# Decoder block on one core: the keys' transposed parts made by a DMA transpose instead of TensorE, in 47 unrolled tiles of 128 keys

## The chip, the cores and the metric

The kernel runs on one core of a Trainium2 chip. The metric is the device time of one execution in microseconds (us). Three executions of the kernel before took 2935.99, 2941.21 and 2945.96 us; the median is 2941.21 us. The engines are TensorE (PE, with its weight loads shown apart as PEld), VectorE (DVE), ScalarE (ACT), GpSimd (POOL) and SyncE (SP), which here issues every DMA.

## The reference

One decoder layer is computed for x of 16 x 112 rows with 512 columns, and a context of 16 x 375 = 6000 rows with 512 columns. It has three parts, each followed by a layer norm: a sparse self attention, a cross attention on the context, and a gated feed forward with ternary weights. The change lies in what the cross attention does first with the context, the keys and values:

```python
kv = (cond @ Wkv + bkv).reshape(1, -1, 2, H, hd)      # 6000 context rows, H = 16 heads of 32
k, v = (kv[:, :, 0], kv[:, :, 1])
...
k = _fq_sym(k, axis=-1)     # per key and head: s = max|k|/127, round(k/s)*s
v = _fq_sym(v, axis=2)      # per column: one scale over all 6000 keys
attn = jnp.einsum('bhqd,bhkd->bhqk', q, k)            # every query sees all 6000 keys
```

## The kernel before, in words

The kernel runs six stages, one after the other, each with its own program for every engine and a barrier behind it: the sparse attention, the queries' projection, **the key stage** (`project_keys`, from L732), the cross attention, the output projection and the feed forward. The change is in the key stage alone, and in the buffers that are loaded for it ahead of time.

The key stage goes over the 6000 context rows in 48 tiles of 125 keys; two tiles are a pair (a chunk of 250 keys, for which one DMA brings the context, already transposed in memory, into one half of `ctxT`). For one tile:

- TensorE multiplies the context with the weights for the keys (`ps_k`) and for the values (`ps_v`), four f32 products of 512 columns each (L849). Each f32 product shows as two matmuls in the trace, so there are eight for the keys and eight for the values.
- VectorE adds the biases (`kf` L922, `vf` L927), quantises the keys head by head (L929 to L935), keeps the running maximum of the values (L934, L936) and writes the quantised keys `kd` (L939).
- ScalarE and GpSimd cut `kd` into three bf16 parts that add up to it: ScalarE writes the high part (L878, semaphore `h`), GpSimd subtracts it (L826, `r2`), ScalarE writes the middle part of the rest (L881, `m`), GpSimd subtracts (L832, `r3`), ScalarE writes the low part (L884, `l`). The parts of four tiles have buffers (`part`, R = 4). The three steps of one tile are spread over three steps of the loop: in step j ScalarE writes the high part of tile j, the middle part of j-1 and the low part of j-2.
- TensorE turns the three parts of tile j-3: twelve transposes of 125 x 128 into `ps_T` (L858). ScalarE copies them into `kTs` (L895, two copies a tile).
- SyncE's queue holds in this order, for each pair: load the context two pairs ahead (L786, after TensorE has used that half), store the values of both tiles (L791), store the keys of an earlier pair (L798, four DMAs, to `k_parts_T` in HBM).

The first four tiles are written out; then a loop (`Fori`) of eleven turns with four tiles each runs on every engine; steps after the loop finish the last three transposes. Behind the tiles, GpSimd reduces the values' maximum over the partitions (L836) and VectorE makes the scales (L952 to L954). The cross attention begins when all stores have landed: it loads `k_parts_T` into `kT` (L1060).

The cross attention has DMA transposes of its own on SyncE's queue: of the 47 blocks of 128 x 128 softmax values of a step, it turns blocks 15 to 23 (nine) with one DMA and blocks 24 to 46 (23) with another (L1042, `FLIGHTS` in L979), each out of `e` into `et`. They are the nearest rows to what the change adds.

Of the kernel before, what the change touches and what calls it, by code (L numbers as in the profile page):

```python
# [7 lines left out]
ALU = mybir.AluOpType  # L8
# [25 lines left out]
KT = 125  # L34
NKT = KEYS // KT
# [670 lines left out]

CH = 2 * KT


def context_source(a, ch):  # L710

    return a["ctxT"].rearrange("(c p) n -> p c n", p=P)[:, :, ds(ch * CH, CH)]
# [9 lines left out]
def key_inputs(nc, ctx, a):  # L722

    wkv, bk, bv = (ctx.enter_context(nc.sbuf_tensor("p3_" + n, shape, F32)) for n, shape in (
        ("wkv", [P, DC, 2 * D]), ("bk", [KT, D]), ("bv", [KT, D])))
    return (wkv, bk, bv), [
        (wkv[:], a["Wkv"].rearrange("(c p) n -> p c n", p=P)),
        (bk[:], row_of(a["bkv"][0:D], KT)), (bv[:], row_of(a["bkv"][D:2 * D], KT)),
    ], ctx.enter_context(nc.semaphore("p3_s_in"))


def project_keys(nc, a, inputs, context, svr, rv, identb, kT_dram, v_dram):  # L732


    with ExitStack() as ctx:
# [12 lines left out]
        kf, kn = sb("kf", [KT, H, HD]), sb("kn", [KT, H, HD])  # L748
        am, sk, rk = sb("am", [KT, H]), sb("sk", [KT, H]), sb("rk", [KT, H])
        kd = sb("kd", [KT, R, D])  # L750
        kd2 = sb("kd2", [KT, 2, D])
        kd3 = sb("kd3", [KT, 2, D])
        part = sb("part", [KT, R, 3, D], BF16)
        kTs = sb("kTs", [P, 2, DC * 3, CH], BF16)
        vf = sb("vf", [KT, R, D])
        vmax, vall = sb("vmax", [P, D]), sb("vall", [P, D])
        ps_k, ps_v = pb("ps_k", [KT, 2, D]), pb("ps_v", [KT, 2, D])
        ps_T = pb("ps_T", [P, 2, 16, P], BF16)
        s = {n: sem("s_" + n) for n in ("k v kf vf kd h m l r2 r3 T ev kst chain vmax vmz vr chain2").split()}
        s_kst = [s["kst"], sem("s_kst1")]  # L760
        s_vst = [sem(f"s_vst_{i}") for i in range(R)]
        LOADED = 16 * len(loads)
        NCH = NKT // 2
        LAG = 3

        def steps(eng, step):

            for j in range(R):
                step(j, j)
            with eng.Fori(1, NKT // R) as k:  # L770
                for r in range(R):
                    step(k * R + r, r)
            for j in range(NKT, NKT + LAG):
                step(j, j % R)

        def has(j, lag):

            return not (isinstance(j, int) and (j < lag or j - lag >= NKT))
# [4 lines left out]
        def _(sp):  # L783
            def load(ch, half):
                sp.wait_ge(s["v"], 2 * (ch - 1))
                sp.dma_start(ctxT[:, half, :, :], context_source(a, ch)).then_inc(s_ctx[half], 16)  # L786

            def store_v(ch, half):
                for sub in range(2):
                    sp.wait_ge(s["vf"], 2 * ch + sub + 1)  # L790
                    sp.dma_start(v_dram[ds((2 * ch + sub) * KT, KT), :], vf[:, 2 * half + sub, :])\  # L791
                      .then_inc(s_vst[2 * half + sub], 16)

            def store_k(ch, half):
                sp.wait_ge(s["ev"], 2 * (ch + 1))
                dst = kT_dram.rearrange("a (c p) n -> p c a n", p=P)
# [12 lines left out]
            for half in range(2):  # L809
                store_v(NCH - 2 + half, half)  # L810
                store_k(NCH - 4 + half, half)
            for half in range(2):
                store_k(NCH - 2 + half, half)
            for half in range(2):
                sp.wait_ge(s_kst[half], 16 * DC * NCH // 2)
            for r in range(R):
                sp.wait_ge(s_vst[r], 16 * NKT // R)

        @block.gpsimd
        def _(pool):  # L820
            def step(j, r):
                if has(j, 0):
# [5 lines left out]
                if has(j, 1):  # L828
# [3 lines left out]
                    pool.tensor_tensor(kd3[:, (r - 1) % 2, :], kd2[:, (r - 1) % 2, :], part[:, (r - 1) % R, 1, :],  # L832
                                       ALU.subtract).then_inc(s["r3"], 1)
            steps(pool, step)
            pool.wait_ge(s["vmax"], NKT)
# [3 lines left out]
        def _(pe):  # L839
            pe.wait_ge(s_in, LOADED)  # L840

            def step(j, r):
                if has(j, 0):
                    half, sub = r // 2, r % 2
                    pe.wait_ge(s_ctx[half], 16 * (j // R + 1) if isinstance(j, int) else 16 * (quotient[0] + 1))
                    for w, (ps, done, used) in enumerate(((ps_k, s["k"], s["kf"]), (ps_v, s["v"], s["vf"]))):
                        later(pe, used, j - 1)
                        for c in range(DC):
# [881 lines left out]
```

## Time and profile before

| | |
|---|---|
| median of three executions | 2941.21 us |
| the profiled execution | 2924.81 us |
| its span, first to last instruction | 2923.0 us |
| stages up to the key stage | 586.9 us |
| key stage, to the cross attention's first load | 407.9 us |
| cross attention | 1590.2 us |
| output projection and feed forward | 338.0 us |
| busy over the whole span | PE 82%, DVE 83%, ACT 74%, POOL 22% |

The shares are means over stages with different limits. In the key stage PE is busy for 373.5 of 407.9 us, DVE for 266.3, ACT for 146.9 and POOL for 111.0, and the 16 DMA engines for 39% of it. The granted clock is given as a share of TensorE's full 2.4 GHz.

### The profile page before, as it was taken

How to read it: one execution, taken by the hardware profiler on the slowest of the kernel's cores; microseconds unless marked ns; L12 is line 12 of the kernel's file. 1: busy time of each engine (PE TensorE's matmuls, PEld its weight loads, DVE VectorE, ACT ScalarE, POOL GpSimd, SP SyncE). 2: the span in 40 equal slices, each digit the busy share in tenths (PEclk: the TensorE clock that was granted, in tenths of full speed). 3: DMA queues.
4: the chain of work that ended last, by engine and by line, in shares of the span. 5: the costliest groups of instructions: out<-in, count | busy, mean ns of one | idle time of the engine just before them, and what ended most of it. 6: DMA issues, size and time to landing. Idle time of an engine off the chain costs nothing. (4 is left out here: it accounts for less than half of the span.)

```text
span 2923.0 us, 61085 instructions
## 1 busy us (share of the span) xinstructions
PE 2396.5 (82%) x22169; PEld 1357.8 (46%) x22176; DVE 2427.2 (83%) x5332; ACT 2170.2 (74%) x2764; POOL 640.8 (22%) x1514
## 2 busy tenths in 40 slices
PE   5888886899999578888888888788888888866997
PEld 2333332444444245555555555555555555533775
DVE  5898897766666599999999999999999999956334
ACT  5888882223333399999999999999999999955432
POOL 0000000022222333333333333332333233200000
PEclk9999996899999699999998999999989998987999
DMA  6000000123434599999999999999989999960001
GB/s 192 3 3 3 3 2 2 71 80 101 122 103 119 99 170 179 174 178 185 172 170 170 184 172 176 180 184 176 168 169 183 172 167 171 191 185 16 1 0 50
DMA packets 1114605, 354.18 MB, mean 121 GB/s; under 512 B 1074906, under 2 KB 1088970, under 8 KB 1114340
## 3 DMA queue, kind: packets, MB, share of 16 engines
q1 hardware_dynamic: 1114340, 350.69, 63.0%
q8 instruction: 161, 2.64, 0.4%
q14 instruction: 104, 0.85, 0.1%
HBM read 75.03 MB, written 39.90 MB: 39 GB/s over the span
## 5 line engine op out<-in xcount | busy, mean ns | idle before, releaser
L1275 DVE TENSOR_SCALAR_CACHE_REDUCE p_sc<-p_ps_s 128x1000 f32<-128x1000 f32 x1344 | 1515.6, 1195 | 51.8 <-PE p_ps_s L1177 44.8
L1252 ACT ACTIVATE p_e<-p_sc,p_bias,q_scales 128x3072 uint16<-128x3072 f32 x448 | 1291.0, 2882 | 81.9 <-POOL p_bias L1129 78.3
L1177 PE MATMUL p_ps_s<-p_kT,p_qs 96*128 96x500 bf16 x2688 | 857.0, 403 | 305.4 <-DVE p_sc L1275 285.4
L1205 PEld LDWEIGHTS p_ps_o<-p_vh,p_et 128*128 128x128 f16 (+1 forms) x10528 | 472.7, 98 | 348.5 <-issue 61.3
L1205 PE MATMUL p_ps_o<-p_vh,p_et 128*128 128x32 f16 (+1 forms) x10528 | 476.6, 178 | 9.0 <-ACT p_et L1236 4.7
L1177 PEld LDWEIGHTS p_ps_s<-p_kT,p_qs 96*128 96x128 bf16 x2688 | 163.6, 100 | 434.3 <-DVE p_sc L1275 382.3
L1188 PE MATMUL p_ps_t<-identb,p_e 128*128 128x128 bf16 x3360 | 284.2, 231 | 4.4 <-ACT p_et L1236 4.4
L826 POOL TENSOR_TENSOR p_kd<-p_kd,p_part 125x512 f32<-125x512 f32 x48 | 55.6, 1158 | 870.5 <-ACT p_part L878 870.5
L532 PE MATMUL p_ps_u<-p_pair,p_w 128*64 128x448 f32 x896 | 221.1, 580 | 22.5 <-DVE p_pair L347 17.8
L347 DVE TENSOR_SCALAR p_pair<-p_hn,p_hb 128x112 f32<-128x112 f32 x1120 | 219.9, 270 | 0.5 <-PE p_ps_u L532 0.5
L878 ACT ACTIVATE p_part<-p_kd 125x512 bf16<-125x512 f32 x48 | 30.2, 630 | 254.9 <-DVE p_kd L939 254.9
L1188 PEld LDWEIGHTS p_ps_t<-identb,p_e 128*128 128x128 bf16 x3360 | 211.1, 103 | 5.6 <-ACT p_e L1252 4.5
L1236 ACT ACTIVATE p_et<-p_ps_t 128x960 int32<-128x960 int32 x224 | 212.3, 948 | 0.0
L416 ACT ACTIVATE p_pair<-p_hn,p_hb 128x112 f32<-128x112 f32 x672 | 208.0, 386 | 0.0
L429 ACT ACTIVATE p_u<-p_ps_u,p_b 128x448 f32<-128x448 f32 x224 | 141.8, 634 | 71.7 <-PE p_ps_u L532 71.6
L849 PE MATMUL p_ps_k<-p_wkv,p_ctxT 128*125 128x512 f32 x384 | 177.9, 607 | 3.8 <-PEq L591 3.8
L1123 POOL TENSOR_SCALAR p_high<-p_top 128x1 f32<-128x1 f32 x224 | 83.6, 373 | 418.8 <-DVE p_sc L1275 371.7
L849 PE MATMUL p_ps_v<-p_wkv,p_ctxT 128*125 128x512 f32 x384 | 172.6, 592 | 0.0
L1123 POOL TENSOR_SCALAR p_high<-p_high,p_top 128x1 f32<-128x1 f32 x224 | 81.3, 363 | 398.9 <-DVE p_sc L1275 398.6
L1614 DVE TENSOR_TENSOR p_hid<-p_ps,p_sig 128x256 f32<-128x256 f32 x77 | 32.5, 422 | 121.7 <-ACT p_sig L1587 121.7
L927 DVE TENSOR_TENSOR p_vf<-p_ps_v,p_bv 125x512 f32<-125x512 f32 x48 | 33.2, 691 | 110.1 <-PE p_ps_v L849 110.1
L1587 ACT ACTIVATE p_sig<-p_ps 128x256 f32<-128x256 f32 x77 | 29.6, 385 | 117.7 <-PE p_ps L1543 117.7
(179 smaller groups left out, 2832.0 us busy)
## 6 DMA issues: line engine op xcount, KB each, us to landing
k_parts_T<-p_kTs SPq DMA_DIRECT2D x96, 187.5 KB, 5.8
p_kT<-k_parts_T SPq DMA_DIRECT2D x96, 187.5 KB, 3.2
p_ctxT<-in_ctxT SPq DMA_DIRECT2D x24, 500.0 KB, 4.1
v_rows<-p_vf SPq DMA_DIRECT2D x48, 250.0 KB
p_vf<-v_rows SPq DMA_DIRECT2D x48, 192.0 KB, 3.3
p_et<-p_e SPq DMA_TRANSPOSE x448, 5.3
p_qs<-q_ints_T SPq DMA_DIRECT2D x48, 112.0 KB, 2.6
p_xa<-in_x SPq DMA_DIRECT2D x4, 896.0 KB, 9.1
```

Source lines behind the costliest of these rows:

```text
L347: ins = dve.tensor_scalar(pair[:, g % RING, r * S:(r + 1) * S], hn[:, par, :], hb[:, par, i:i + 1], 0.0, ALU.add, ALU.max)
L416: ins = act.activation(pair[:, g % RING, r * S:(r + 1) * S], hn[:, par, :], ACT.Relu, bias=hb[:, par, i:i + 1])
L429: act.activation(u[:, g % RING, :], ps_u[:, g % 2, 0:GI // 2 * S], ACT.Relu, bias=b2[:, 0:1]).then_inc(s_u, 1)
L532: ins = pe.matmul(ps_u[side * F2:(side + 1) * F2, g % 2, 0:half], w2[:], pair[:, g % RING, side * half:(side + 1) * half], start=True, sto ...
L849: ins = pe.matmul(ps[:, r % 2, :], ctxT[:, half, c, sub * KT:(sub + 1) * KT], wkv[:, c, w * D:(w + 1) * D], start=(c == 0), stop=(c == DC ...
L1123: pool.tensor_scalar(high[:, par, i:i + 1], src, top[:, par, at:at + 1], top[:, par, at + 1:at + 2], ALU.max, ALU.max).then_inc(s["top"], 1)
L1177: ins = pe.matmul(ps_s[:, g % 2, b, 0:MW], qs[:, h % 2, t * P:(t + 1) * P], kT[:, h % 2, g * GW + b * MW:g * GW + (b + 1) * MW], start=Tru ...
L1188: ins = pe.transpose(ps_t[:, i, at:at + P], e[:, par, j * P:(j + 1) * P].bitcast(BF16), identb[:])
L1205: ins = pe.matmul(ps_o[:, h % 2, t * HD:(t + 1) * HD], et[0:rows, par, j, :].bitcast(FP16), vh[0:rows, h % 2, j * HD:(j + 1) * HD], start= ...
L1236: act.activation(et[:, par, 0:EDGES[NT], :].rearrange("p j q -> p (j q)").bitcast(I32), ps_t[:].rearrange("p b n -> p (b n)")[:, 0:EDGES[N ...
L1252: act.activation(e[:, par, lo:hi], sc[:, par, lo:hi], ACT.Exp, bias=bias[:, par:par + 1], scale=sq[:].rearrange("p h t -> p (h t)")[:, ds( ...
L1275: dve.tensor_scalar(sc[:, par, g * GW:(g + 1) * GW].rearrange("p (b n) -> p b n", b=GB), ps_s[:, g % 2, :, 0:MW], 1.0, None, ALU.mult, ALU ...
```

## The change

The tiles get 128 keys: 46 full ones and a last one of 112 keys, in 24 pairs. The loops are gone: every engine's program lists all tiles. TensorE's twelve transposes a tile, their buffer `ps_T` and ScalarE's copies into `kTs` go; in their place SyncE issues one DMA transpose a tile (`turn`), which reads the tile's three parts (128 x 1536 bf16) and writes the twelve turned blocks into `kTs`. ScalarE's write of the high part into a `part` buffer now waits for the turn of the tile four before; a turn waits for the low part of its tile (`l`) and for the stores of the keys that used its half of `kTs`. In `kTs` the twelve blocks of a tile lie 256 columns apart, since two tiles share a half.

```diff
-CH = 2 * KT
+CH = 2 * P
...
+        part = sb("part", [P, R, 3, D], BF16)
+        kTs = sb("kTs", [P, 2, 3 * DC, CH], BF16)
...
-        ps_T = pb("ps_T", [P, 2, 16, P], BF16)
...
+        s_turn = [sem(f"s_turn{i}") for i in range(R)]
...
-            def load(ch, half):
+            def load(ch):
+                width = min((ch + 1) * CH, KEYS) - ch * CH
                 sp.wait_ge(s["v"], 2 * (ch - 1))
-                sp.dma_start(ctxT[:, half, :, :], context_source(a, ch)).then_inc(s_ctx[half], 16)
...
+                sp.dma_start(ctxT[:, ch % 2, :, 0:width], context_source(a, ch)).then_inc(s_ctx[ch % 2], 16)
...
+            def store_v(j):
+                sp.wait_ge(s["vf"], j + 1)
+                sp.dma_start(v_dram[j * P:j * P + rows(j), :], vf[0:rows(j), j % R, :]).then_inc(s_vst[j % R], 16)
...
+            def turn(j):
+                ch, sub = j // 2, j % 2
+                sp.wait_ge(s["l"], j + 1)
+                if ch >= 2:
+                    sp.wait_ge(s_kst[ch % 2], 16 * DC * (ch // 2))
+                sp.dma_start_transpose(kTs[:, ch % 2, :, sub * P:(sub + 1) * P],
+                                       part[:, j % R, :, :].rearrange("p n d -> p (n d)")).then_inc(s_turn[j % R], 16)
+
+            def store_k(ch):
+                width = min((ch + 1) * CH, KEYS) - ch * CH
+                for j in range(2 * ch, min(2 * ch + 2, TILES)):
+                    sp.wait_ge(s_turn[j % R], 16 * (j // R + 1))
+                dst = kT_dram.rearrange("n (c p) k -> p n c k", p=P)
                 for c in range(DC):
-                    sp.dma_start(dst[:, c, :, ds(ch * CH, CH)], kTs[:, half, c * 3:(c + 1) * 3, :])\
-                      .then_inc(s_kst[half], 16)
-
-            for ch in range(2):
-                load(ch + 2, ch)
-                store_v(ch, ch)
-            with sp.Fori(1, NCH // 2 - 1) as k:
-                for half in range(2):
-                    load(2 * k + 2 + half, half)
-                    store_v(2 * k + half, half)
-                    store_k(2 * k - 2 + half, half)
+                    sp.dma_start(dst[:, :, c, ch * CH:ch * CH + width],
+                                 kTs[:, ch % 2].rearrange("p (n c) k -> p n c k", n=3)[:, :, c, 0:width])\
+                      .then_inc(s_kst[ch % 2], 16)
+
+            for j in range(TILES + 4):
+                if j % 2 == 0 and j // 2 + 1 >= 2 and j // 2 + 1 < NCH:
+                    load(j // 2 + 1)
+                if j % 2 == 0 and 4 <= j and j // 2 - 2 < NCH:
+                    store_k(j // 2 - 2)
+                if j < TILES:
+                    store_v(j)
+                if 2 <= j and j - 2 < TILES:
+                    turn(j - 2)
+            for ch in range((TILES + 3) // 2 - 1, NCH):
+                store_k(ch)
...
+            for j in range(TILES):
+                ch, sub, n = j // 2, j % 2, rows(j)
+                pe.wait_ge(s_ctx[ch % 2], 16 * (ch // 2 + 1))
+                for w, (ps, done, used) in enumerate(((ps_k, s["k"], s["kf"]), (ps_v, s["v"], s["vf"]))):
+                    later(pe, used, j - 1)
                     for c in range(DC):
-                        for n in range(3):
-                            ins = pe.transpose(ps_T[:, (c * 3 + n) // 8, (c * 3 + n) % 8, 0:KT],
-                                               part[:, o, n, c * P:(c + 1) * P], identb[0:KT, 0:KT])
-                    ins.then_inc(s["T"], 1)
...
+                        ins = pe.matmul(ps[0:n, j % 2, :], ctxT[:, ch % 2, c, sub * P:sub * P + n],
+                                        wkv[:, c, w * D:(w + 1) * D], start=(c == 0), stop=(c == DC - 1))
+                    ins.then_inc(done, 1)
...
+            for j in range(TILES + 2):
+                if j < TILES:
                     act.wait_ge(s["kd"], j + 1)
-                    later(act, s["T"], j - R + 1)
-                    act.activation(part[:, r, 0, :], kd[:, r, :], ACT.Copy).then_inc(s["h"], 1)
-                if has(j, 1):
+                    if j >= R:
+                        act.wait_ge(s_turn[j % R], 16 * (j // R))
+                    act.activation(part[:, j % R, 0, :], kd[:, j % R, :], ACT.Copy).then_inc(s["h"], 1)
...
-                    o = (r - LAG) % R
-                    act.wait_ge(s["T"], j - LAG + 1)
...
-                    for b, n in ((0, 8), (1, 4)):
-                        ins = act.activation(kTs[:, o // 2, b * 8:b * 8 + n, (o % 2) * KT:(o % 2 + 1) * KT],
-                                             ps_T[:, b, 0:n, 0:KT], ACT.Copy)
-                    ins.then_inc(s["ev"], 1)
```

SyncE's queue in the loop before, for one pair of tiles, from the load of the context to the first of the four stores of the keys (`v`, `vf` and `ev` are TensorE's values, VectorE's values and ScalarE's copies):

```order
L786 ISA [waits p3_s_v]
L786 DMA p_ctxT<-in_ctxT 128x4x250
L790 ISA
L791 ISA [waits p3_s_vf]
L791 DMA v_rows<-p_vf 125x512
L790 REGISTER_ALU
L791 ISA [waits p3_s_vf]
L791 DMA v_rows<-p_vf 125x512
L795 ISA
L798 ISA [waits p3_s_ev]
L798 DMA k_parts_T<-p_kTs 128x3x250
```

SyncE's queue now, for one pair in the steady part (`l` is the low part, `turn` a turn's landing, `kst` the landing of the keys' stores):

```order
L771 DMA p_ctxT<-in_ctxT 128x4x256 [waits p3_s_v]
L791 DMA k_parts_T<-p_kTs 128x3x256 [waits p3_s_turn3,p3_s_turn2]
L791 DMA k_parts_T<-p_kTs 128x3x256 x3
L775 DMA v_rows<-p_vf 128x512 [waits p3_s_vf]
L782 DMA_TRANSPOSE p_kTs<-p_part 128x12x128 [waits p3_s_kst0,p3_s_l]
L775 DMA v_rows<-p_vf 128x512 [waits p3_s_vf]
L782 DMA_TRANSPOSE p_kTs<-p_part 128x12x128 [waits p3_s_kst0,p3_s_l]
```

The load of the context now stands directly behind the second turn of the pair before, and the stores of the keys behind the load wait for that same turn to land.

The end of SyncE's queue in the stage now (before, the last two pairs' stores of the keys stand there, with no turn between them):

```order
L791 DMA k_parts_T<-p_kTs 128x3x256 [waits p3_s_turn3,p3_s_turn2]
L791 DMA k_parts_T<-p_kTs 128x3x256 x3
L775 DMA v_rows<-p_vf 112x512 [waits p3_s_vf]
L782 DMA_TRANSPOSE p_kTs<-p_part 128x12x128 [waits p3_s_kst0,p3_s_l] x2
L791 DMA k_parts_T<-p_kTs 128x3x256 [waits p3_s_turn1,p3_s_turn0]
L791 DMA k_parts_T<-p_kTs 128x3x256 x3
L782 DMA_TRANSPOSE p_kTs<-p_part 128x12x128 [waits p3_s_kst1,p3_s_l]
L791 DMA k_parts_T<-p_kTs 128x3x112 [waits p3_s_turn2]
L791 DMA k_parts_T<-p_kTs 128x3x112 x3
```

The last tile's turn stands behind the stores of the pair before it, and its own stores behind its landing.

TensorE's program before, the last tile of the loop and what follows it up to the cross attention's products:

```order
L849 MATMUL p_ps_k<-p_wkv,p_ctxT 125x512 x4
L849 MATMUL p_ps_v<-p_wkv,p_ctxT 125x512 x4
L858 MATMUL p_ps_T<-identb,p_part 128x125 x12
L865 REGISTER_ALU
L865 COMPARE_AND_BRANCH
L858 MATMUL p_ps_T<-identb,p_part 128x125 x36
L735 UNCONDITIONAL_BRANCH
```

and now, the last two tiles and the branch out of the stage:

```order
L840 MATMUL p_ps_k<-p_wkv,p_ctxT 128x512 x4
L840 MATMUL p_ps_v<-p_wkv,p_ctxT 128x512 x4
L840 MATMUL p_ps_k<-p_wkv,p_ctxT 112x512 x4
L840 MATMUL p_ps_v<-p_wkv,p_ctxT 112x512 x4
L732 UNCONDITIONAL_BRANCH
```

Nothing is left on TensorE in this stage but the products.

## Rows read from the trace of the kernel before

**Rows 1.** Busy time by stretch of the key stage (us, and instructions).
```profile
core 0: us, PE busy (x) PEld busy (x) DVE busy (x) ACT busy (x) POOL busy (x), PEclk, DMA share, GB/s
596.70:610.50 13.80, 13.80 (x33) 6.03 (x33) 10.87 (x21) 1.78 (x3) 2.31 (x3) 1.00 0.22 68
596.70:970.80 374.10, 358.66 (x1280) 166.44 (x1279) 255.83 (x470) 136.69 (x226) 105.15 (x93) 1.00 0.39 105
763.40:770.00 6.60, 6.60 (x20) 2.88 (x19) 3.64 (x6) 3.04 (x5) 2.27 (x2) 1.00 0.78 237
970.80:994.80 24.00, 5.07 (x49) 4.23 (x48) 9.30 (x13) 10.16 (x17) 5.89 (x7) 0.58 0.51 107
```

**Rows 2.** Waits in the key stage: total us, times, longest.
```profile
DVE p_vf L927 <- PE p_ps_v L849: 110.1, 48, 2.8
```

**Rows 3.** Timeline of PE in the loop: start us, us, instruction.
```profile
762.25 0.82 PE L858 MATMUL p_ps_T<-identb,p_part 125*128 125x125 bf16 x12 [0.86 <-ACT p_kTs L895]
762.91 3.65 PE L849 MATMUL p_ps_k<-p_wkv,p_ctxT 128*125 128x512 f32 x8
766.40 3.60 PE L849 MATMUL p_ps_v<-p_wkv,p_ctxT 128*125 128x512 f32 x8
```

**Rows 4.** Line 927, all of it; then its first and third on the timeline.
```profile
L927 DVE TENSOR_TENSOR p_vf<-p_ps_v,p_bv x48: 690/691/693, 596.7 to 970.8; 125x512 f32<-125x512 f32 x48
...
596.72 0.69 DVE L927 TENSOR_TENSOR p_vf<-p_ps_v,p_bv 125x512 f32<-125x512 f32 x1 [2.64 <-PE p_ps_v L849]
...
610.46 0.69 DVE L927 TENSOR_TENSOR p_vf<-p_ps_v,p_bv 125x512 f32<-125x512 f32 x1 [1.25 <-PE p_ps_v L849]
```

**Rows 5.** Timeline from the values' bias to the low part.
```profile
770.03 0.69 DVE L927 TENSOR_TENSOR p_vf<-p_ps_v,p_bv 125x512 f32<-125x512 f32 x1 [2.74 <-PE p_ps_v L849]
...
775.08 0.63 ACT L878 ACTIVATE p_part<-p_kd 125x512 bf16<-125x512 f32 x1 [5.55 <-DVE p_kd L939]
...
776.14 0.61 ACT L884 ACTIVATE p_part<-p_kd 125x512 bf16<-125x512 f32 x1
```

**Rows 6.** SyncE's queue in one pair (issue us); landing times of L786, then L798.
```profile
761.58 0.41 SPq L786 DMA_DIRECT2D p_ctxT<-in_ctxT  x1
762.27 0.84 SPq L791 DMA_DIRECT2D v_rows<-p_vf  x2
763.41 4.32 SPq L798 DMA_DIRECT2D k_parts_T<-p_kTs  x4
...
DMA to landing us min/median/max: 3.9/4.1/4.4
...
DMA to landing us min/median/max: 2.4/5.8/8.3
```

**Rows 7.** Cross attention's DMA transposes: nine blocks, 23 blocks, all 448.
```profile
L1042 SPq DMA_TRANSPOSE p_et<-p_e x1: 1422/1422/1422, 1016.4 to 1016.4; - x1
DMA to landing us min/median/max: 3.3/3.3/3.3
...
L1042 SPq DMA_TRANSPOSE p_et<-p_e x1: 3469/3469/3469, 1019.2 to 1019.2; - x1
DMA to landing us min/median/max: 5.3/5.3/5.3
...
L1042 SPq DMA_TRANSPOSE p_et<-p_e x448: 1242/3218/4630, 1016.4 to 2578.6; - x150
...
DMA to landing us min/median/max: 3.2/5.3/7.9
```

**Rows 8.** The stage's end: GpSimd's subtraction, the last scale, the next stage's loads.
```profile
L826 POOL TENSOR_TENSOR p_kd<-p_kd,p_part x48: 1154/1158/1164, 602.5 to 976.6; 125x512 f32<-125x512 f32 x48
...
992.42 0.43 DVE L954 TENSOR_SCALAR v_scales<-v_scales 128x512 f32<-128x512 f32 x1
...
994.81 3.43 SPq L1060 DMA_DIRECT2D p_kT<-k_parts_T  x6
```

More of the change, by code:

```diff
@@ L747, in project_keys, with rows @@
         ctxT, s_ctx = context[0][0], [of_half[2] for of_half in context]
[L748 to L755, printed above, removed]
-        vmax, vall = sb("vmax", [P, D]), sb("vall", [P, D])
-        ps_k, ps_v = pb("ps_k", [KT, 2, D]), pb("ps_v", [KT, 2, D])
-        ps_T = pb("ps_T", [P, 2, 16, P], BF16)
-        s = {n: sem("s_" + n) for n in ("k v kf vf kd h m l r2 r3 T ev kst chain vmax vmz vr chain2").split()}
-        s_kst = [s["kst"], sem("s_kst1")]
-        s_vst = [sem(f"s_vst_{i}") for i in range(R)]
-        LOADED = 16 * len(loads)
[L763 to L778, printed above, removed]
+        kf, kn = sb("kf", [P, H, HD]), sb("kn", [P, H, HD])
+        am, sk, rk = sb("am", [P, H]), sb("sk", [P, H]), sb("rk", [P, H])
+        kd, kd2, kd3 = sb("kd", [P, R, D]), sb("kd2", [P, 2, D]), sb("kd3", [P, 2, D])
+        part = sb("part", [P, R, 3, D], BF16)
+        kTs = sb("kTs", [P, 2, 3 * DC, CH], BF16)
+        vf = sb("vf", [P, R, D])
+        vmax, vall = sb("vmax", [P, D]), sb("vall", [P, D])
+        ps_k, ps_v = pb("ps_k", [P, 2, D]), pb("ps_v", [P, 2, D])
+        s = {n: sem("s_" + n) for n in "k v kf vf kd h m l r2 r3 chain vmax vmz vr chain2".split()}
+        s_turn = [sem(f"s_turn{i}") for i in range(R)]
+        s_kst = [sem(f"s_kst{i}") for i in range(2)]
+        s_vst = [sem(f"s_vst{i}") for i in range(R)]
+        LOADED = 16 * len(loads)
+        NCH = -(-TILES // 2)
+        def rows(j):
+            return P if j < TILES - 1 else REST
         block = ctx.enter_context(nc.Block())
@@ L816, in _ @@
             for r in range(R):
-                sp.wait_ge(s_vst[r], 16 * NKT // R)
+                sp.wait_ge(s_vst[r], 16 * len(range(r, TILES, R)))
         @block.gpsimd
         def _(pool):
-            def step(j, r):
-                if has(j, 0):
+            for j in range(TILES + 1):
+                r = j % R
+                if j < TILES:
                     pool.wait_ge(s["h"], j + 1)
@@ L827, in step @@
                         .then_inc(s["r2"], 1)
[L828 removed]
+                if j >= 1:
+                    q = (j - 1) % R
                     pool.wait_ge(s["m"], j)
@@ L840, in _ @@
             pe.wait_ge(s_in, LOADED)
[L842 to L848, printed above, removed]
-                            ins = pe.matmul(ps[:, r % 2, :], ctxT[:, half, c, sub * KT:(sub + 1) * KT],
-                                            wkv[:, c, w * D:(w + 1) * D], start=(c == 0), stop=(c == DC - 1))
-                        ins.then_inc(done, 1)
-                if has(j, LAG):
-                    o = (r - LAG) % R
-                    pe.wait_ge(s["l"], j - LAG + 1)
-                    later(pe, s["ev"], j - LAG)
-                    for c in range(DC):
-                        for n in range(3):
-                            ins = pe.transpose(ps_T[:, (c * 3 + n) // 8, (c * 3 + n) % 8, 0:KT],
-                                               part[:, o, n, c * P:(c + 1) * P], identb[0:KT, 0:KT])
-                    ins.then_inc(s["T"], 1)
@@ L899, in _ @@
-            quotient = [0]
-            for j in range(R):
-                step(j, j)
-            for j in range(R, 2 * R):
-                step(j, j % R)
-            with act.Fori(2, NKT // R) as k:
-                quotient[0] = k
-                for r in range(R):
-                    step(k * R + r, r)
-            for j in range(NKT, NKT + LAG):
-                step(j, j % R)
+                    act.activation(part[:, (j - 2) % R, 2, :], kd3[:, (j - 2) % 2, :], ACT.Copy).then_inc(s["l"], 1)
```

88 lines of the change are left out of this document (23 added, 65 removed).

## The prediction

> **What bounds the kernel now.** I split the key stage by time first, then asked who waits, then went through one tile. In the loop TensorE is busy for 358.66 of 374.1 us; VectorE has 255.83, ScalarE 136.69, GpSimd 105.15, and the DMA engines 39% [rows 1]. The one large wait that matters is VectorE's on the values' product, 110.1 us in 48 waits [rows 2]: VectorE comes round early and TensorE is late, every time. So TensorE sets the pace here. One tile on it is twelve transposes (0.82 us to the next matmul), then 3.65 us for the keys and 3.60 for the values, with some waits on ScalarE's copies, as the 0.86 us before the transposes [rows 3]. The first tiles have no transposes yet: from the first values' bias to the third are 610.46 - 596.72 = 13.74 us, 6.87 a tile [rows 4], with TensorE busy for all of it and its clock at 1.00, which is 2.4 GHz [rows 1]. Over all 48 tiles the same line goes from 596.7 to 970.8, 374.1 us in 47 steps, 7.96 a tile [rows 4]. The difference, 1.09 us a tile, is the transposes and the waits that come with them.
>
> **What goes.** The transposes, the waits on ScalarE's copies, the loop's branches, and one tile of 48. A weight of 128 columns in place of 125 streams the same 512 columns through TensorE, and the other engines' instructions keep their length per partition, so I cost the three keys more at nothing; what hides them is that a matmul's time here is that of its 512 columns. If TensorE stays the bound, the new tiles follow at the 6.87 us of the first ones: 46 steps x 6.87 = 316.0 us in place of 374.1, a gain of 58.1 us. (47 x 1.09 = 51.2 of it are transposes and waits, 6.87 the tile less.) VectorE is next: 255.83 / 47 = 5.44 us a tile of work [rows 1], so it has 1.4 us to spare; ScalarE loses its copies and falls below that. TensorE's clock has no reason to fall: it was at 1.00 while TensorE was busy without a gap [rows 1].
>
> **What comes: the turn.** The key stage of before has no DMA transpose; the nearest rows are the cross attention's. Nine blocks took 1.42 us to issue and landed 3.3 us after the issue began; 23 blocks took 3.47 and 5.3 [rows 7]. That is (3.47 - 1.42) / 14 = 0.146 us a block. Twelve blocks: 1.42 + 3 x 0.146 = 1.86 us to issue, 3.3 + 3 x (5.3 - 3.3) / 14 = 3.7 us to land. The bounds are those of all 448: 1.24 to 4.63 us to issue, 3.2 to 7.9 to land, which hold flights of 23 blocks behind a full DMA queue. I take 1.86 and 3.7, since the two single flights bracket the size and the DMA engines are free at that moment of the pair. As for room: 0.39 x 374.1 = 146 us of DMA time, and 47 x 12 x 0.146 = 82 more, in 316 us make 72%.
>
> The cross attention's turned blocks lie one behind the other, the key stage's 256 columns apart. The Trainium skill (DMA: Bandwidth & Descriptors, Latency and other measured facts) gives DMA transposes 261 GB/s where the middle dimension is not contiguous, against 350 to 400 where it is. Here a contiguous block of 32 KiB at 0.146 us makes 224 GB/s [rows 7], so the trace is below both of the page's figures. If the page's ratio, about 0.7, came on top, a turn would take 2.6 us, 0.75 more; the next paragraph has 0.9 us of slack for it, so by the page the time would be the same within a few us.
>
> **The wait that it adds: the context's load.** SyncE issues in order, and the load for the pair that starts with tile j+2 stands behind the turn of tile j-3. That turn waits for the low part of j-3, which ScalarE writes in the step of tile j-1. I count from the moment V at which the values of tile j-1 are ready on TensorE. From the values' bias to the end of the low part: 776.14 + 0.61 - 770.03 = 6.72 us [rows 5]; with 0.1 for the wake-up, the turn is issued at V + 6.8, the load at V + 8.75, and it lands 4.1 us later [rows 6], at V + 12.85. Meanwhile TensorE has two tiles to multiply and wants the load at V + 13.74. It fits, with 0.9 us to spare. Before, the same load was free of the chain: it stood ahead of the stores and waited for TensorE's values alone.
>
> **SyncE's round** for one pair: the turn of j-3 lands (3.7 us, the load's issue within it), four stores of keys (4.32), two of values (0.84 for two), the other turn's issue (1.86), and some 0.6 of wake-ups: 11.3 us in 13.74. ScalarE's new wait: the turn of tile j-4 is issued at the latest behind the four stores, some 8.6 us after TensorE's values of j-2, and lands 4 to 6 us later; ScalarE writes that buffer again 13.74 + 5.05 = 18.8 us after them (5.05 is 775.08 - 770.03 [rows 5]). At least 4 us to spare, so nothing is added there.
>
> **The tail.** From the last values' bias to the next stage's first load are 994.8 - 970.8 = 24.0 us before [rows 4, 8]. Now, from the last tile's values: the turn of tile 43 lands at 3.7, four stores to 8.0, the values' store and two turns to 12.2, the second landing at 14; four stores to 18.3; the last tile's turn lands at about 22.2; its four stores, 3 x 1.08 until the last is issued and 2.4 at the least until it has landed [rows 6], to 27.8; and the step to the next stage, from the end of the last scale at 992.42 + 0.43 to 994.81, 2.0 [rows 8], to 29.7 or 29.8. The last tile's low part is ready earlier, at 5.7 + 3 x 1.16 + 0.6 = 9.8 (GpSimd's subtractions, [rows 8]). So the tail costs 5.7 us more; at best nothing more, at worst, with the long landings, some 10.
>
> **The sum** against the profiled execution: 2924.81 - 58.1 + 5.7 = 2872.4 us. The median of the runs shown is 16.4 us above that execution; the change takes nothing from that difference, so the prediction for the median is 2941.2 - 52.4 = 2888.8, say 2889 us.
>
> **Rivals.**
> 1. *The load comes late.* The 0.9 us of slack rests on a turn of 1.86 us. With the median issue of the 448 (3.22) the load lands 0.8 us late by the same working, with the longest (4.63) and a landing of 4.4 it lands 2.2 us late. The two halves of the context's buffer each go through this loop once in two pairs, so a pair loses half of that: 0.4 to 1.1 us, over 22 loads 9 to 24 us. That gives 2898 to 2913 us. For it: the turn's data go through the same DMA engines directly ahead of the load's. Against it: at that moment the stores of the keys, at 78% of the DMA engines [rows 1], have been issued for five us.
> 2. *SyncE's round becomes the bound, and the kernel gets slower.* The gain is used up when a pair takes 13.74 + 52.4 / 23 = 16.0 us. With the longest landing of the cross attention (7.9), the stores as they are (4.32 + 0.84) and a second turn that is held up behind the stores' data for 4.63, the round is 17.7 us, and the time 2889 + 23 x (17.7 - 13.74) = 2980 us. For it: the stores wait for a landing, not for an issue, and an issue in a full queue does take so long (the four stores take 4.32 us together [rows 6]). Against it: both numbers are of 23 blocks, and of a stage in which turns follow each other without a pause.
>    The Trainium skill (VectorE: DVE Perf Modes, The three transpose paths) puts one 128 x 128 bf16 transpose at 1309 ns by DMA and 390 by TensorE. If that held block by block, a turn would take 15.7 us and a pair 31.4, and this rival would stand at some 3300 us; but 23 blocks landed in 5.3 us [rows 7], 0.23 us each, so it gets no chance of its own beyond this rival's.
> 3. *The change gains too little to be seen:* SyncE's round or the loads take back all but a few us, a pair at 15.6 to 16.0 us: 2932 to 2941. There is no mechanism for just this; it is what lies between 1 and 2.
>
> **How the numbers follow.** The forecast has 0.62; its own range is 2880 (a tail no longer than before, and the runs' own spread of 5 us) to 2897. The late load has 0.24, the middle 0.06, the slower case 0.08. The range takes in the forecast and the late load: 2879 to 2916, which leaves out the middle, the slower case and a little of either end. About 0.3% (9 us) is what a measurement of this kernel tells from no change; faster is the forecast and the late load, 0.86; same 0.06; slower 0.08.
>
> **What would show it.** In the trace after: the tiles at 6.87 us each, TensorE busy without gaps from the first tile to the last and the last values' bias near 913 us; turns of about 1.9 us issue and 3.7 landing; the context's loads landing before TensorE asks, with no wait of a product on a DMA; 29 to 30 us from the last values' bias to the next stage's load. The prediction is wrong if TensorE waits for the context in every pair (rival 1 gives its size by the wait), if SyncE waits more for turns than for TensorE and ScalarE (rival 2), if VectorE's or ScalarE's chain lengthens, or if the other stages move.

## The result, and the profile after

The changed kernel takes 2863.94 us (median of 4 runs, 2862.88 to 2865.39) against 2938.6 us of the kernel before (4 runs on the same chip, 2929.23 to 2945.96): a ratio of 0.9748, 95% interval 0.9718 to 0.9778. The profiled execution of after took 2862.88 us, with a span of 2861.1. The gain between the medians is 74.7 us; between the two profiled executions it is 2924.81 - 2862.88 = 61.9. The forecast had 52.4 for both.

First the stretches of the kernel after: busy time (us, and instructions) by engine, granted clock, DMA share, GB/s. The first is from the first values' bias to the last, which answers to [rows 1, 4]; the second is the tail up to the next stage's first load [rows 8]; the third is the whole stage from its first product; the last is everything behind it.

```profile
core 0: us, PE busy (x) PEld busy (x) DVE busy (x) ACT busy (x) POOL busy (x), PEclk, DMA share, GB/s
600.10:915.90 315.80, 315.78 (x736) 139.19 (x734) 249.26 (x460) 75.19 (x135) 102.24 (x90) 1.00 0.75 180
915.90:939.80 23.90, 0.00 (x0) 0.00 (x0) 9.30 (x13) 4.18 (x7) 6.55 (x8) 0.59 0.73 156
590.10:939.80 349.70, 325.78 (x752) 143.58 (x752) 259.77 (x475) 79.36 (x142) 108.79 (x97) 0.96 0.72 173
939.80:2861.10 1921.30, 1555.01 (x18340) 998.43 (x18340) 1686.47 (x3061) 1638.40 (x1435) 526.51 (x1411) 0.93 0.85 152
```

The last two stretches in the profile of before, with the same columns:

```profile
586.90:994.80 407.90, 373.53 (x1344) 174.95 (x1344) 266.30 (x485) 146.85 (x241) 111.04 (x99) 0.97 0.39 103
994.80:2923.00 1928.20, 1559.08 (x18333) 1001.31 (x18340) 1687.46 (x3061) 1638.65 (x1435) 529.58 (x1411) 0.92 0.84 151
```

TensorE is busy for 315.78 of 315.80 us at a clock of 1.00: no gap is left in 46 steps of 6.865 us. The stage is 407.9 - 349.7 = 58.2 us shorter, and the tail, 23.9 us, is as long as before. Behind the stage the work is the same (18340 weight loads in both), and the stretch is 6.9 us shorter at a slightly higher clock. Ahead of the stage after is 3.2 us longer (590.1 against 586.9), so 3.7 of the 61.9 us lie outside the stage.

The values' bias of after, all of it, and the waits in the loop (total us, times, longest):

```profile
L873 DVE TENSOR_TENSOR p_vf<-p_ps_v,p_bv x47: 693/693/693, 600.1 to 915.9; 128x512 f32<-128x512 f32 x46, 112x512 f32<-112x512 f32 x1
...
DVE p_vf L873 <- PE p_ps_v L840: 58.5, 46, 2.6
PEld p_ps_k L840 <- DMA p_ctxT<-in_ctxT: 1.0, 3, 0.5
```

VectorE still waits for TensorE at every tile, half as long as in [rows 2]. The weight loads wait for the context three times, 1.0 us in all. SyncE's queue around one pair (issue us), then the landing times of L782 (the turns), L771 (the context) and L791 (the keys' stores):

```profile
792.21 1.43 SPq L782 DMA_TRANSPOSE p_kTs<-p_part  x1
793.68 0.88 SPq L771 DMA_DIRECT2D p_ctxT<-in_ctxT  x1
795.98 2.22 SPq L791 DMA_DIRECT2D k_parts_T<-p_kTs  x4
798.24 0.64 SPq L775 DMA_DIRECT2D v_rows<-p_vf  x1
799.08 1.62 SPq L782 DMA_TRANSPOSE p_kTs<-p_part  x1
800.74 1.23 SPq L775 DMA_DIRECT2D v_rows<-p_vf  x1
...
L782 SPq DMA_TRANSPOSE p_kTs<-p_part x47: 1280/1487/2615, 620.5 to 931.1; - x47
DMA to landing us min/median/max: 3.7/4.1/5.1
...
L771 SPq DMA_DIRECT2D p_ctxT<-in_ctxT x22: 427/880/1032, 608.0 to 903.6; - x22
DMA to landing us min/median/max: 3.1/4.2/4.7
...
L791 SPq DMA_DIRECT2D k_parts_T<-p_kTs x96: 365/490/1057, 631.3 to 936.7; - x96
DMA to landing us min/median/max: 1.8/3.0/3.9
```

and TensorE at the same moment:

```profile
792.12 3.60 PE L840 MATMUL p_ps_k<-p_wkv,p_ctxT 128*128 128x512 f32 x8
795.55 3.60 PE L840 MATMUL p_ps_v<-p_wkv,p_ctxT 128*128 128x512 f32 x8
798.99 3.60 PE L840 MATMUL p_ps_k<-p_wkv,p_ctxT 128*128 128x512 f32 x8
```

The load issued at 793.68 lands, at the median of 4.2, at 797.9; TensorE wants it at 799.0. So about 1.1 us is to spare in the usual pair; the three short waits above are of pairs that had less. Against [rows 6] the four stores of the keys take 2.22 us to issue in place of 4.32 and land in 3.0 us in place of 5.8. The tail on SyncE's queue and VectorE:

```profile
915.92 0.69 DVE L873 TENSOR_TENSOR p_vf<-p_ps_v,p_bv 112x512 f32<-112x512 f32 x1 [1.24 <-PE p_ps_v L840]
919.53 2.02 SPq L791 DMA_DIRECT2D k_parts_T<-p_kTs  x4
...
922.67 4.21 SPq L782 DMA_TRANSPOSE p_kTs<-p_part  x2
928.97 2.03 SPq L791 DMA_DIRECT2D k_parts_T<-p_kTs  x4
931.09 1.44 SPq L782 DMA_TRANSPOSE p_kTs<-p_part  x1
935.21 1.99 SPq L791 DMA_DIRECT2D k_parts_T<-p_kTs  x4
...
939.77 2.66 SPq L997 DMA_DIRECT2D p_kT<-k_parts_T  x6
```

### The profile page after: what moved, and what is told of

Same layout as the page of the kernel before. It is cut to its first block and busy times, and to the rows that moved or that the text cites. A ratio compares the mean times of both kernels' runs of the same rounds, so it can differ in the third digit from the quotient of the medians.

```text
span 2861.1 us, 58858 instructions
## 1 busy us (share of the span) xinstructions
PE 2349.0 (82%) x21584; PEld 1324.8 (46%) x21584; DVE 2420.1 (85%) x5322; ACT 2102.7 (73%) x2665; POOL 635.5 (22%) x1512
## 5 line engine op out<-in xcount | busy, mean ns | idle before, releaser
L819 POOL TENSOR_TENSOR p_kd<-p_kd,p_part 128x512 f32<-128x512 f32 x47 | 54.3, 1154 | 817.8 <-ACT p_part L851 817.8
L851 ACT ACTIVATE p_part<-p_kd 128x512 bf16<-128x512 f32 x47 | 29.6, 630 | 258.9 <-DVE p_kd L884 258.9
L840 PE MATMUL p_ps_k<-p_wkv,p_ctxT 128*128 128x512 f32 (+1 forms) x376 | 171.9, 600 | 3.8 <-PEq L589 3.8
L840 PE MATMUL p_ps_v<-p_wkv,p_ctxT 128*128 128x512 f32 (+1 forms) x376 | 169.0, 592 | 0.0
L840 PEld LDWEIGHTS p_ps_k<-p_wkv,p_ctxT 128*128 128x128 f32 (+1 forms) x376 | 72.3, 193 | 95.3 <-issue 94.3
```

The source lines that it names most:

```text
L840: ins = pe.matmul(ps[0:n, j % 2, :], ctxT[:, ch % 2, c, sub * P:sub * P + n], wkv[:, c, w * D:(w + 1) * D], start=(c == 0), stop=(c == DC ...
```

## The experiments

The theory: the stage follows TensorE's pace, and the transposes with their waits were 1.09 us a tile of it. The rivals: the loops' branches were a good part of it; or the gain is SyncE's, and the same queue will soon be the bound. Two questions came with the result: why the tail cost nothing, and where the rest of the gain lies.

**Both kernels again.** `c_before` and `c_before_2` are the kernel before, `c_after` and `c_after_2` the changed kernel; the four ran on three chips between them.

> The kernel before once more, for a second profile. Its median lies 14 to 16 us above its first profiled execution (2924.81), the changed kernel's only 1 us. If the difference is in the stages that the change doesn't touch (theory): the key stage again takes 408 us from its first matmul to the next stage's first load, and a longer run is longer in the sparse attention or the cross attention. If it is in the key stage (rival): that stage takes 410 to 425 us in a run of 2938 us.

> A third profile of the kernel before. Within the runs of one kernel the time goes with the mean granted clock of the whole span (before: 0.919 at 2941 us, 0.930 at 2926 to 2933). Theory (the part of the gain beyond the key stage, some 10 to 14 us in the medians, is the granted clock in stages that the change doesn't touch): again 408 us for the key stage, and the longer the run the lower its clock outside that stage. Rival: the key stage itself differs by more than 2 us between profiles.

> The changed kernel again, on the same chip as the two parts: 2863 us, ratio 0.975; a key stage of 350 us to the next stage's first load, 6.87 us a tile. Of the 52 us forecast and 62 to 75 measured, this gives the size beside before on one chip.

> The changed kernel once more beside these, on their chip. The runs of before at a clock of 0.930 are at 2930 us on two chips, those of the changed kernel at 2865: theory, 58 us of it in the key stage, whatever the chip (349 us to the next stage's first load), the rest with the granted clock in the other stages; ratio 0.975 to 0.978. Rival: a key stage that differs by more than 2 us.

The ratios of after were 0.975 (0.9727 to 0.9773; 2868.25 us) and 0.9737 (0.9703 to 0.9771; 2861.11 us). The one run each of before took 2929.79 and 2933.26 us. The key stage took 408.1 and 408.0 us in before, and 349.2 and 349.6 in after: 58.2 to 58.9 us between any two profiles. Behind it, before has 1927.5 and 1931.7 us, after 1927.6 and 1924.5: this part moves by some us from run to run of the same kernel, and the key stage doesn't. Ahead of it, before has 592.4 and 591.8 us, where the first profile of before had 586.9; after has 589.6 and 588.7, and 590.1 in its first profile.

Much of the rest of the gain goes with the granted clock. Over the runs made beside these experiments (43 of before, on three chips) and those of after (15, with the four above) before has 2935.6 us at a mean clock of 0.9255, after 2863.8 at 0.9300. Within each kernel a run with a clock higher by 0.001 is 1.4 us (before) or 1.6 us (after) shorter. At the same clock, 0.930, with five runs each, the means are 2929.0 and 2865.3, 63.7 us apart. So of the 71.8 us between the means, some 58 is the key stage's, about 8 goes with the clock, and some 5 has no row. That runs at a higher clock are shorter is seen; that the clock is the cause of these 8 us is argued from it and not shown by a run. Why after is granted more clock outside the stage was not found; the span's mean is also over another mix of stretches, since the stage that shrank is one with a high clock.

**Only the loops written out.** `e2_unrolled_125` is before without its loops:

```diff
-            with pe.Fori(1, NKT // R) as k:
-                quotient[0] = k
-                for r in range(R):
-                    step(k * R + r, r)
+            for j in range(R, NKT):
+                step(j, j % R)
```

and so on each engine.

> The kernel before with its loops written out, nothing else changed (48 tiles of 125, TensorE's transposes). Theory (TensorE's transposes and the waits on ScalarE's copies are what went): the step of 7.96 us a tile stays within 0.1 us, the time at 2934 to 2940, ratio to before 0.998 to 1.001. Rival (the loops themselves cost, at their ends or by what they make of the runs): 7.6 us a tile or less, 2915 to 2925, ratio about 0.994.

It took 2932.5 us, just under the range expected, ratio 0.9983 (0.997 to 0.9996). From the first values' bias to the last:

```profile
602.30:975.40 373.10, 358.69 (x1284) 165.40 (x1283) 255.40 (x470) 137.33 (x226) 105.62 (x93) 1.00 0.40 106
```

373.1 in place of 374.1 us. The loops were worth 1 us here, and 1.7 in the whole stage (406.2). That rival falls.

**After, with TensorE turning.** `e3_tensore_128` is after with 47 tiles and no loops, but the keys go through TensorE and ScalarE as before:

```diff
-                sp.dma_start_transpose(kTs[:, ch % 2, :, sub * P:(sub + 1) * P], ...)
+                    for q in range(3 * DC):
+                        ins = pe.transpose(ps_T[:, q // 8, q % 8, :], part[:, o, q // DC, ...], identb[:])
```

> The changed kernel's 47 unrolled tiles of 128 keys, but turned by TensorE and copied by ScalarE as before. Theory: one tile of 7.96 us less and the rest as before, 2928 to 2933, ratio 0.996 to 0.998; the four stores of keys, now in rows of 512 bytes, take about 2 us to issue in place of 4.3, and the tail gets 2 to 4 us shorter. Rival (the tiles' size and the unrolling hold much of the gain, not the turn): 2890 to 2905, ratio 0.985 or less.

It took 2914.63 us, ratio 0.9917 (0.9896 to 0.9938). The same stretch, and the wait of the transposes:

```profile
600.40:965.90 365.50, 353.70 (x1252) 163.55 (x1250) 249.15 (x460) 134.98 (x221) 103.11 (x91) 1.00 0.37 110
...
PE p_ps_T L846 <- ACT p_kTs L869: 11.7, 21, 0.6
```

46 steps of 7.95 us: the pace of before, with weights of 128 columns. So the 58.3 us of the loop split into 8.6 for the tile less and the loops (374.1 - 365.5) and 49.7 for the turn itself (365.5 - 315.8). Its whole key stage took 398.4 us, 9.5 less than before, where 10 to 12 were expected; but the run as a whole was shorter than expected by some 14 us, at a mean clock of 0.932 over its six runs (before on that chip: 0.924). So a gain outside the stage comes here without the DMA transposes, and these are not needed for it. The four stores take 2.0 us to issue, as expected, but the tail is 23.1 us (965.9 to 989.0), 0.9 shorter than before where I had expected 2 to 4. Also, its stores of the keys landed in 2.7 us, where those of `e2_unrolled_125` landed in 6.4 (DMA, queue, operation, issues, KB each, median us to landing; the second row is that of `e2_unrolled_125`):

```profile
k_parts_T<-p_kTs SPq DMA_DIRECT2D x92, 192.0 KB, 2.7
```

```profile
k_parts_T<-p_kTs SPq DMA_DIRECT2D x96, 187.5 KB, 6.4
```

**The stores' rows.** Tiles of 128 make the stored rows 512 bytes where they were 500. `e4_rows_500` is after with rows of 500 bytes, one behind the other; it stores 250 of each pair's 256 keys, and leaves the other six out. Two more things change with the rows' length: the rows start 500 bytes apart, and the last pair, which has 112 keys in after, stores 250 as well.

```diff
-    sp.dma_start(dst[:, :, c, ch * CH:ch * CH + width], kTs[...][:, :, c, 0:width])
+    sp.dma_start(dst[:, :, c, ch * 250:(ch + 1) * 250], kTs[...][:, :, c, 0:250])
```

> The changed kernel with the keys stored in rows of 500 bytes, 250 bytes-columns apart as before, in place of 512 (250 of each pair's 256 keys are stored, so six of 256 keys are left out and the keys lie as in the tiles of 125). Theory (the forecast tail of 29.7 us came out at 23.9 because rows of 512 bytes store faster): the four stores take 4 us or more to issue instead of 2.0, the tail is 28 to 31 us, the time 4 to 8 us above the changed kernel's. Rival (the stores are faster because TensorE's and ScalarE's part is gone, or for another reason than the row): 2.0 to 2.4 us, tail 24 us, same time.

It took 2869.84 us, ratio 0.98 (0.9785 to 0.9815). The stores, and the tail on SyncE's queue:

```profile
L791 SPq DMA_DIRECT2D k_parts_T<-p_kTs x96: 365/490/833, 627.9 to 936.1; - x96
...
DMA to landing us min/median/max: 2.4/4.8/8.2
...
928.57 2.68 SPq L782 DMA_TRANSPOSE p_kTs<-p_part  x1
934.63 2.02 SPq L791 DMA_DIRECT2D k_parts_T<-p_kTs  x4
940.74 2.65 SPq L997 DMA_DIRECT2D p_kT<-k_parts_T  x6
```

The landing goes from 3.0 to 4.8 us, the longest from 3.9 to 8.2, and the last values' bias (912.4) to the next stage's load is 28.3 us in place of 23.9. Of these 4.4 us, 2.9 have come up by the time the last turn has landed (22.2 us behind the bias, 19.3 in after); the other 1.5 are the last pair's stores, which are also more than twice as large here. I had expected the issue of four stores at 4 us or more, and it stayed at 2.0: the rows (their length or where they start, which this run does not split) set how long the data take, not the issue. The trace of before says the same. Its last four stores, in rows of 500 bytes, took 2.0 us to issue:

```profile
L798 SPq DMA_DIRECT2D k_parts_T<-p_kTs x4: 373/500/516, 988.2 to 989.7; - x4
...
DMA to landing us min/median/max: 2.4/3.4/3.7
```

In the loop of before the four stand directly behind the context's load and the values' stores and took 4.32 us [rows 6]; here, as at the end of before, they stand behind a wait. No run varies that place alone.

**The load one place later.** `e5_load_late` issues the context's load behind the four stores of the keys instead of ahead of them.

```diff
-                if j % 2 == 0 and j // 2 + 1 >= 2 and j // 2 + 1 < NCH:
-                    load(j // 2 + 1)
                 if j % 2 == 0 and 4 <= j and j // 2 - 2 < NCH:
                     store_k(j // 2 - 2)
+                if j % 2 == 0 and j // 2 + 1 >= 2 and j // 2 + 1 < NCH:
+                    load(j // 2 + 1)
```

> The changed kernel with the context's load behind the four stores of keys in SyncE's queue instead of ahead of them. Theory (the loop through the turn and the load has about 1.2 us to spare, in the trace: load landed at 797.9, wanted at 799.0, and what comes late is lost by half in each pair): the load lands 4.5 us later, TensorE waits some 3.4 us in two pairs, 1.7 us a pair, 22 x 1.7 = 37 us more, 2903 us. Rival (TensorE's data are never short, the order in the queue doesn't matter): same time.

It took 2942.13 us, ratio 1.0027 (1.0011 to 1.0043): the whole gain is gone, where I had expected half. The loop, its wait, TensorE around one such wait, and the clock before, in and behind the eight matmuls that follow it:

```profile
599.60:985.90 386.30, 348.11 (x736) 149.41 (x734) 250.03 (x460) 75.18 (x135) 103.23 (x91) 0.91 0.59 148
...
PE p_ps_k L840 <- DMA p_ctxT<-in_ctxT: 38.2, 11, 4.1
...
800.72 3.60 PE L840 MATMUL p_ps_v<-p_wkv,p_ctxT 128*128 128x512 f32 x8
807.82 6.48 PE L840 MATMUL p_ps_k<-p_wkv,p_ctxT 128*128 128x512 f32 x8 [3.50 <-DMA p_ctxT<-in_ctxT]
...
804.40:807.80 3.40, 0.00 (x0) 0.00 (x0) 3.23 (x7) 0.00 (x0) 1.11 (x2) 0.83 0.96 262
807.80:814.20 6.40, 6.38 (x9) 2.79 (x10) 1.54 (x3) 1.67 (x3) 2.26 (x2) 0.56 0.73 167
814.20:818.00 3.80, 3.80 (x11) 1.65 (x10) 0.93 (x2) 0.00 (x0) 0.00 (x0) 1.00 0.61 167
```

The waits are where and as long as the working had them: 11 of 3.5 us, one in two pairs. But behind the one shown the granted clock is 0.56 on average, near the lower level of 1.2 GHz, and eight matmuls take 6.48 us in place of 3.60; behind the other waits they take 6.3 to 6.7, and 5.4 behind the last and shortest. 11 x (3.5 + 2.9) = 70 us, and the steps grew by 386.3 - 315.8 = 70.5. So a wait of TensorE cost nearly twice its length here.

**The load one place earlier.** `e7_load_early` issues it ahead of the turn in front of it, and the last tile's turn ahead of the stores of the pair before.

```diff
-                if j % 2 == 0 and j // 2 + 1 >= 2 and j // 2 + 1 < NCH:
-                    load(j // 2 + 1)
+                if j == TILES + 1:
+                    turn(TILES - 1)
...
-                if 2 <= j and j - 2 < TILES:
+                if j % 2 == 1 and (j + 1) // 2 + 1 < NCH:
+                    load((j + 1) // 2 + 1)
+                if 2 <= j and j - 2 < TILES - 1:
                     turn(j - 2)
```

> The changed kernel with the context's load issued ahead of the turn (behind the values' store of the odd tile), and the last tile's turn ahead of the stores of the pair before it. Theory (TensorE is already without gaps, so the load's new place is worth only the 1.0 us of waits seen; the tail becomes that of GpSimd's and VectorE's scales): 315 us from the first to the last tile, a tail of 22 to 23 us in place of 23.9, the time 1 to 3 us below the changed kernel's, not to be told apart. Rival (the load behind the turn cost more than the waits show): 5 us or more below.

It took 2867.24 us, ratio 0.9751 (0.9725 to 0.9778): not to be told from after. The loop:

```profile
598.40:914.20 315.80, 315.80 (x736) 139.25 (x734) 249.10 (x460) 75.17 (x135) 102.23 (x90) 1.00 0.73 180
```

It has no wait for the context; the tail, up to 936.6, is 22.4 us, 1.5 less.

**What comes next.** `e6_three_products` is after with three of the four products of each sum; a quarter of the sum is left out. `e8_three_early` is that with the order of `e7_load_early`.

```diff
-                    for c in range(DC):
+                    for c in range(DC - 1):
...
-                                        wkv[:, c, w * D:(w + 1) * D], start=(c == 0), stop=(c == DC - 1))
+                                        wkv[:, c, w * D:(w + 1) * D], start=(c == 0), stop=(c == DC - 2))
```

> The changed kernel with three of the four products for keys and values on TensorE (a quarter of the sum is left out). Theory (TensorE alone sets 6.87 us a tile, VectorE comes next): TensorE needs 5.15 us a tile, VectorE 5.6 with its gaps, and the load's loop gives (12.5 + 2 x 5.15) / 4 = 5.7; so 5.65 to 5.8 us a tile, 46 x 1.1 to 1.2 = 50 to 56 us less, 2812 us. Rival (SyncE's round of some 11 us a pair or the DMA engines, busy 75%, are next to the bound): 6.3 to 6.9 us a tile, 0 to 25 us less.

> Three of four products on TensorE (a quarter of the sum left out) together with the early load. With the load in its place behind the turn, three products gave 6.39 us a tile: 34.6 us of waits for the context and, in what was left, matmuls at a granted clock of 0.93. Theory (the load's loop is what bounds there, with TensorE's clock falling behind each wait, and VectorE is the bound only without it): no waits on the context, 5.6 to 5.8 us a tile, 2810 to 2815 us, some 28 us less than with the load behind the turn. Rival (SyncE's round of 11 us a pair with the turns is the next bound anyway): 6.2 to 6.4 us a tile, the same 2839 us.

They took 2839.13 us, ratio 0.968 (0.9665 to 0.9695), and 2825.26 us, ratio 0.9604 (0.9575 to 0.9633). The loop of the first with its wait on TensorE, then of the second, with SyncE's largest wait:

```profile
599.10:893.10 294.00, 259.40 (x552) 109.56 (x550) 266.34 (x460) 74.88 (x135) 101.78 (x90) 0.93 0.80 193
...
PE p_ps_k L840 <- DMA p_ctxT<-in_ctxT: 34.6, 15, 4.4
```

```profile
596.80:883.20 286.40, 253.59 (x553) 106.72 (x551) 267.72 (x461) 74.05 (x133) 101.23 (x89) 0.96 0.88 197
...
PE p_ps_k L842 <- DMA p_ctxT<-in_ctxT: 30.7, 18, 3.4
...
SPq L788 <- DMA p_kTs<-p_part: 62.5, 21, 3.7
```

A quarter of TensorE's products less makes a tile 6.39 and 6.23 us, not the 5.6 to 5.8 expected. So TensorE's own pace is the 6.87 of after, and right behind it stand two others. SyncE waits 62.5 us for turns to land in the second run, 3 us a pair, the loads follow late, and a pair takes about 12.5 us. But VectorE is close to it: it is busy for 267.72 of 286.40 us, where it had 249.26 in after for the same work. Its multiplication for the quantised keys (L878 in `e6_three_products`) has two lengths, here in two tiles of that run:

```profile
786.36 1.24 DVE L878 TENSOR_TENSOR p_kn<-p_kf,p_rk 128x512 f32<-128x512 f32 x1
...
793.48 0.69 DVE L878 TENSOR_TENSOR p_kn<-p_kf,p_rk 128x512 f32<-128x512 f32 x1
```

In both runs it took 1.24 us in each of the 70 tiles in which one of GpSimd's subtractions ran at the same time, and 0.69 in each of the 23 in which none did; in after it took 0.69 in all 47. With the long one VectorE comes to 6.08 us a tile where it does not wait, 12.2 a pair. So the expectation fell for both kernels, but which of SyncE's round, VectorE and the DMA engines (88% busy) sets the 12.5 us was not separated.

## Why the prediction was right, and where it was wrong

The mechanism of the gain was forecast right, and its size in the loop too. The time was forecast 24.9 us too high, and two steps of the sum failed: the offset from the execution to the median, which was carried over unchanged (15.3 us), and the tail (5.8 us).

**The pace of TensorE** (46 x 6.87 = 316.0 us, 58.1 less) was right: 315.8, and 58.3 less. The first two tiles of before, which had no transposes yet [rows 4], showed the pace of all tiles after. The weights of 128 columns cost nothing (3.60 us for eight matmuls, as in [rows 3]), and the loops were 1 us.

**The turn** was taken at 1.86 us to issue and 3.7 to land, from [rows 7]; the medians are 1.49 and 4.1. The sizes are off in opposite senses, and both were inside the bounds. That its blocks lie 256 columns apart added nothing to be seen in the issue, which was below the sum for contiguous blocks; whether the 0.4 us more until landing come from that or from busier DMA engines (75% in place of 39%) was not separated. The Trainium skill (DMA: Bandwidth & Descriptors, Latency and other measured facts) gives 261 GB/s for a middle dimension that isn't contiguous. The prediction put the ratio of this to the contiguous figure on top of 1.86 us, which made 2.6, and that did not come. Taken by itself, the figure of the Trainium skill would, as an estimate, make 1.5 us of a turn's 393 KB. The median issue of 1.49 us does not speak against it, but no run shows that a turn's issue is the time of its data.

**The context's load**: 0.9 us to spare were forecast, 1.1 are there. Rival 1, the late load, didn't come. `e5_load_late` shows how near it was, and that its price was set too low: rival 1 counted the wait alone, and the clock behind the wait adds 2.9 us to each 3.5. (Its 0.8 us late holds with a landing of 4.4 us; with the 4.1 of the working, an issue of 3.22 makes the load 0.5 us late.) With one place later in the queue the kernel is as slow as before. The rival on the slower side had another mechanism (SyncE's round), and that did not come either: in the stage of after SyncE waits 91.5 us for ScalarE's low parts and 34.6 for turns. But `e8_three_early` runs at 12.5 us a pair with SyncE's round next to the bound, 1.2 under TensorE's 13.74; the working had 11.3.

**The tail was a wrong term of the sum**: +5.7 us were forecast, and it is 23.9 us against 24.0. The step that failed is the one that carried the stores of [rows 6] over, four at 4.32 us to issue. That is their price in the loop of before, behind a load and the values' stores; at the end of the same stage, behind a wait, four took 2.0 us (the line under `e4_rows_500`), and after, four take 2.0 too. The chain of the tail is the one that was forecast, step for step: the second turn landed at 13.1 us behind the last values' bias (forecast 14), the stores behind it were issued by 15.1 (18.3), the last turn landed by 19.3 (22.2), and its stores and the step to the next stage took 4.6 (7.6). So the order was right, and of the 5.8 us some 4 are the issue of the last two blocks of stores.

Another 0.6 us is a misreading of [rows 8]: the step to the next stage was counted from the last scale, at 992.85, but the last store of the keys, issued at 989.7, landed 3.7 us later, at 993.4, so the step is 1.4 us and not 2.0; in after it is 1.1. The landing was taken at 2.4 us and was 2.0 at the most, for a last pair that holds 112 keys only. So the rows of 512 bytes are not what the term had wrong. `e4_rows_500` comes near the forecast with its 28.3 us, but by later landings and a larger last pair, not by the issue that the working had priced.

**From the execution to the median, the larger error**: the prediction took the 16.4 us by which the runs of before lie above their profiled execution over unchanged. After has its profiled run at 2862.88 and its median at 2863.94, 1.1 us above. The profiled execution of before, 2924.81 us at a clock of 0.931, was shorter than any of the 43 later runs of before (2925.61 the shortest), which have a mean clock of 0.9255. At 1.4 us for 0.001 some 5.5 x 1.4 = 7.7 us of that offset go with the clock. It was also short ahead of the key stage, where it took 586.9 us and the two later profiles of before 592.4 and 591.8; and the median of the three runs shown, 2941.21, was 5.6 above the mean of the 43. These parts overlap; together they say that the offset belonged to one execution and three runs, not to the kernel. 2872.4, the sum before that step, less the 5.8 us of the tail is 2866.6, which is 3.7 above the profiled execution of after. So of the 24.9 us between forecast and median, 5.8 are the tail's, 15.3 this offset's, and 3.7 lie outside the stage (6.9 less behind it, 3.2 more ahead of it). That other stages move was one of the signs that the prediction had named against itself.

**What stays open**: why after is granted a higher clock outside the key stage, and so why the means of all runs gained some 13 us more than the stage did. `e3_tensore_128` has it too, `e2_unrolled_125` little of it (a mean clock of 0.927). Tiles of 128 and rows of 512 bytes are what the first shares with after and the second does not, but `e4_rows_500` was not run often enough to tell.

## What to carry to other kernels

A loop's first turns, where a part of the work is not there yet, show the pace without that part. A saving of a busy engine counts in full as long as nothing makes it wait: look for the load with the least slack and price its lateness at the clock's loss as well as the wait. Take the price of a DMA's issue from a place like the one that it will have in its queue: the same four stores took 4.32 us behind a load and other stores, and 2.0 behind a wait. And compare one profiled execution with another, or a median with a median, at a like clock.

## What the runs showed of the hardware

- A wait of 3.5 us in TensorE's otherwise gapless f32 products was followed by a clock of 0.56 over 6.4 us; eight matmuls took 6.48 us in place of 3.60 (`e5_load_late`, where ten of eleven waits were followed by 6.3 to 6.7 us). The waits of up to 0.9 us on ScalarE in the loop of before [rows 3], with bf16 transposes behind them, left the clock at 1.00 [rows 1].
- Stores of 128 x 3 rows landed in 2.7 to 3.0 us (median) with rows of 512 bytes, and in 4.8 to 6.4 with rows of 500, which also start 500 bytes apart. Four of them took 2.0 to 2.3 us to issue with either row behind a wait, and 4.32 with rows of 500 directly behind a load and two other stores.
- A VectorE multiplication of 128x512 f32 took 1.24 us in each of 70 cases in which a GpSimd subtraction ran at the same time, and 0.69 in each of 23 in which none did (`e6_three_products`, `e8_three_early`).
- A DMA transpose of twelve blocks of 128 x 128 bf16 took 1.49 us to issue and landed 4.1 us after the issue began (medians of 47), while the DMA engines were busy for 75% of the time.
- The kernel's time followed its mean granted clock from run to run: 1.4 us less for 0.001 more in before (43 runs), 1.6 in after (15 runs).
